# Two of four feature minima on GpSimd, and narrowing transfers issued in threes

### What is the reference?

```python
x = x + 0.5 * ffn(layernorm(x), ...)          # router, 8 experts, top 2, shared expert
x = x + attn(layernorm(x), ...)
x = x + 0.5 * ffn(layernorm(x), ...)          # the same weights again
# in attn, 16 heads of 64, 256 features each:
q, k, v = split(x @ w_qkv.T)
q_f = elu(einsum('bhnd,hdf->bhnf', q, proj)) + 1.0
k_f = elu(einsum('bhnd,hdf->bhnf', k, proj)) + 1.0
kv = einsum('bhnf,bhnd->bhfd', k_f, v)
attn = einsum('bhnf,bhfd->bhnd', q_f, kv) / (einsum('bhnf,bhf->bhn', q_f, k_sum) + EPS)
```

### What was edited?

The minima of tiles 1 and 3 go to GpSimd, which does them in order between its DMA issues. A head pair's three narrowing transfers are issued one behind the other, without a wait between them; ahead of them GpSimd waits until the three of the pair before have landed.

```diff
@@ heads(), feature(n) on VectorE
-                    v.wait_ge(*at("e", (n, q)))
-                    v.tensor_single_scalar(e, e, 1.0, ALU.min).then_inc(*up("emin", (n, q)))
+                    if q % 2 == 0:
+                        v.wait_ge(*at("e", (n, q)))
+                        v.tensor_single_scalar(e, e, 1.0, ALU.min).then_inc(*up("emin", (n, q)))
...
-                    v.wait_ge(*at("emin", (n, q)))
+                    v.wait_ge(*at("pmin" if q % 2 else "emin", (n, q)))
@@ narrow(n) on GpSimd
-            if n >= 2:
+            if n >= 21:
                 g.wait_ge(*at(f"narrow{n % 2}", n - 2))
@@ gpsimd
-        for i in range(1, 8):
+        for n in range(36):
+            for q in (1, 3):
+                if not (n >= 32 and q < 2 or n < 4 and q >= 2):
+                    g.wait_ge(*at("e", (n, q)))
+                    g.tensor_single_scalar(ee[q][:], ee[q][:], 1.0, ALU.min).then_inc(*up("pmin", (n, q)))
+            i = (n + 1) // 4
+            if n % 4 != 3 or i == 8 or i == 9:
+                continue
             g.wait_ge(*at("f_mm", (4 * i - 1, 3 if i > 1 else 1)))
             if i < 7:
                 pair_k(i + 1)
...
-            for n in range(3 * i - 3, 3 * i):
-                narrow(n)
+            if i > 1:
+                for k in range(2):
+                    g.wait_ge(*at(f"narrow{k}", 3 * i - 4 - (3 * i - 4 - k) % 2))
+            for k in range(3 * i - 3, 3 * i):
+                narrow(k)
```

### Where does the old version spend its time?

How to read it: one execution, slowest core, us unless ns; L and a number is a source line. 1 busy time by engine, 2 the same in 40 slices (tenths; PEclk the granted TensorE clock), 3 DMA queues, 4 the chain that set the end, 5 groups by cost and what they waited for, 6 DMA issues and landing times.

```text
span 2602.7 us, 34081 instructions; the slowest of 8 cores (2550.8 to 2602.7 us)
## 1 busy us (share of the span) xinstructions
PE 2122.8 (82%) x11172; PEld 1054.4 (41%) x11172; DVE 794.1 (31%) x1215; ACT 779.1 (30%) x883; POOL 442.3 (17%) x715
## 2 busy tenths in 40 slices
PE   6979979899472884677778999999999999999761
PEld 6735435344121331233343444444444544444320
DVE  4422213101324064688540211212034222300213
ACT  3215302121012464577433122222212531212020
POOL 3113100003406100000120111111011310000515
PEclk7689989999776897899798999999989999999895
DMA  9999885999997279998329367484436885778997
GB/s 229 178 177 261 177 203 165 183 300 184 306 329 244 60 117 115 122 118 122 65 49 185 90 109 167 89 166 102 113 114 231 245 266 173 231 236 293 288 361 231
DMA packets 158912, 481.21 MB, mean 185 GB/s; under 512 B 15424, under 2 KB 37712, under 8 KB 143840
## 3 DMA queue, kind: packets, MB, share of 16 engines
q0 software_dynamic: 52880, 266.68, 51.4%
q1 hardware_dynamic: 105872, 212.37, 24.6%
HBM read 483.40 MB, written 176.16 MB: 253 GB/s over the span
## 4 chain that ended last, share of the span: by engine, by line
PE 57%; DMA 22%; DVE 7%; issue 5%; ACT 3%; another core or an unknown queue 3%; POOL 2%; SPq 0%; DVEq 0%; POOLq 0%; ACTq 0%
PE PS L385 17%; PE PS L534 9%; PE PS L522 8%; DMA xps<-xq 7%; PE PS L319 7%; PE PK L265 3%; PE PS L341 3%; DMA st<-hss 3%; DMA os<-ob 3%; PE PS L406 2%; DMA xg<-xns,smap 2%; DMA sbs<-wsh 2%; DMA xq<-x 2%; DVE bst L565 1%
## 5 line engine op out<-in xcount | busy, mean ns | idle before, releaser
L385 PE MATMUL PS<-whole,st 128*128 x1872 | 452.6, 402 | 132.7 <-DMA st<-hss 91.9
L385 PEld LDWEIGHTS PS<-whole,st 128*128 128x128 bf16 x1872 | 190.1, 102 | 378.8 <-issue 198.6
L522 PE MATMUL PS<-yT,mw 128*128 128x512 bf16 x1024 | 233.7, 392 | 5.3 <-DMA mw<-w 4.1
L534 PE MATMUL PS<-mw,hM 128*128 128x512 bf16 x1024 | 237.9, 396 | 0.0
L319 PE MATMUL PS<-yT,ws 128*128 128x512 bf16 x1024 | 227.6, 383 | 2.7 <-DVE ct L650 2.7
L341 PE MATMUL PS<-ws,hT 128*128 128x512 bf16 x1024 | 223.6, 380 | 0.1
L967 ACT COPY ob<-PS 128x1024 f32<-128x1024 f32 x80 | 79.3, 992 | 444.4 <-PE PS L385 320.9
L421 PE MATMUL PK<-yT,wqk 128*128 128x512 bf16 x512 | 129.8, 399 | 34.4 <-DMA wqk<-wqk 33.7
L522 PEld LDWEIGHTS PS<-yT,mw 128*128 128x128 bf16 x1024 | 103.2, 101 | 133.6 <-issue 21.2
L385 PE MATMUL PS<-whole,xp 128*128 x624 | 155.2, 393 | 1.8 <-issue 0.6
L565 DVE BATCH_NORM_STATS2 bst<-PS 128x6 f32<-128x512 f32 x64 | 41.4, 689 | 377.4 <-PE PS L489 377.4
(11 more groups left out here) (158 smaller groups left out, 2362.9 us busy)
## 6 DMA issues: line engine op xcount, KB each, us to landing
st<-hss SPq DMA_DIRECT2D x76, 512.0 KB, 7.6
os<-ob SPq DMA_DIRECT2D x76, 512.0 KB, 6.5
whole<-wexp POOLq DMA_DIRECT2D x32, 1024.0 KB, 35.7
mw<-w POOLq DMA_DIRECT2D x32, 1024.0 KB, 15.9
wbs<-wexp POOLq DMA_DIRECT2D x32, 1024.0 KB, 19.3
whole<-wbs POOLq DMA_DIRECT2D x32, 1024.0 KB, 16.6
xss<-xp SPq DMA_DIRECT2D x38, 512.0 KB, 5.7
hss<-hq SPq DMA_DIRECT2D x76, 256.0 KB, 3.9
```

The lines of the kernel that those rows point to most:

```text
L385: mm = pe.matmul(ps[:, hs(half)], src[:, half, cs(kk)], whole[:, bass.ds(v - wa, 1024)].bitcast(BF16), start=(kk == 0), stop=(kk == 7))
L522: mm = pe.matmul(ps[:, hs(half)], mw1[g // 2 % 4][:, kk, cs(2 * (g % 2) + half)], yT[:, kk, ts(t)], start=(kk == 0), stop=(kk == 7))
L534: pe.matmul(ps[:, hs(half)], hM[:, fc, cs(q)], mw2[fc // 8][:, fc % 8, hs(half)], start=(fc == 0), stop=False)
```

### What were the times without the change?

| | |
|---|---|
| median of 3 runs | 2604.67 us (2597.12 to 2717.38) |
| profiled execution | 2604.71 us, span 2602.7 us (core 3) |
| spans of the eight cores | 2550.8 to 2602.7 us |
| busy: PE, DVE, ACT, POOL | 82%, 31%, 30%, 17% |
| granted TensorE clock, mean of core 3 | 0.900 |

### Did it help?

Run time went up by 2.6%.

| | before | after |
|---|---|---|
| median | 2605.6 us (4 runs, 2597.12 to 2717.38) | 2671.88 us (4 runs, 2665.67 to 2883.74) |
| ratio of after to before | | 1.0255, 95% interval 1.0229 to 1.0281 |
| profiled execution: spans of the cores | 2550.8 to 2602.7 us | 2609.3 to 2673.7 us |
| core 3: span | 2602.7 us | 2666.9 us |

The kernel is slower by 2.6%. The rows of before came from core 3, so core 3 is read here too; its span grew by 64.2 us. First the groups by line of the changed kernel on core 3 between 925 and 1340 us, the attention stage (columns as in the earlier trace rows). GpSimd and VectorE answer apart, so there are two fences.

The account below looks back on a forecast made before the run. VectorE and the DMA engines were taken as nearly full in the attention stage. Shorter steps, the hold at step 8 and the DMA queue at step 28 summed to about +2 us: 2606 us, range 2586 to 2628.

Parts of the forecast that it names:

- VectorE's relief: Attention stage: two minima of 0.42 us per step leave VectorE, 0.84 us of a step of 8.71 us; about half counted.
- I assume 1 to 1.5 us, hidden behind the VectorE work on the other tile: Attention steps: a minimum on GpSimd, priced by no row, takes 1 to 1.5 us, covered by VectorE's work.
- The step of 8.3 us: Attention stage: a step falls from 8.71 to 8.3 us, as about half of the 0.84 us saved is counted.
- the sum had them gain: Attention stage after the hold: sixteen steps to step 28 give back 6 us, the last eight 3 us.
- The hold was seen, and sized at 7 us: Step 8's second tile waits for the third transfer until 1042.01 us; step 12's comes at about 1076 instead of 1068.8 us.
- Replaced, not removed: Attention stage: the old wait for wqk, 33.7 us in all, gives way to GpSimd's new wait for three narrowing transfers.
- The DMA queue as the cap: Second tile of step 28 waits for transfer 17, until about 1216 us against 1208.15 before: 8 us late.
- The way to slower: GpSimd minimum over 2.5 us delays VectorE about 0.8 us each; 36 steps add 58 us, 2662 us; slower given 0.05.

### Why was the prediction wrong?

The forecast was 2606 us, no change, with VectorE's relief mostly taken by the DMA queue. The kernel took 2671.88 us, 1.0255 of before.

**The main cause.** GpSimd needs 2.78 us for a minimum that VectorE does in 0.42 us, and it does its minima (tiles 1 and 3 of the four of a step) in its own order, behind its waits for transfers. VectorE therefore stood 121.8 us waiting for GpSimd ahead of key tiles: 51.5 us in one piece, "the hold", while GpSimd stood at the new wait for three transfers, and some 2.3 us in each of the other steps. Cutting both (half of each minimum back on VectorE, no wait for transfers in front of the minima) brought the kernel to 1.0027 of the kernel before; taking away that wait alone left 1.0142; with the narrowing transfers in threes but all minima on VectorE it was 0.9979. The halved minimum alone left 1.0175 (1.0090 to 1.0260), which by itself does not tell it from the changed kernel; its worth shows with the wait gone too (1.0142 to 1.0027) and in the attention stage. There, on the mean of the cores, the change added 59 us (324.6 to 383.6); without the wait 25 of them came back, with the halved minimum 21, with both 47.

**The step that failed first: "I assume 1 to 1.5 us, hidden behind the VectorE work on the other tile".** Both halves were wrong. The time was 2.78 us. And the cover was small: GpSimd can start tile 1's minimum only when ScalarE has finished its exponential, 0.6 us before VectorE is through with tile 0. To lose nothing, GpSimd would have to be done in about the 0.6 us of cover plus the 0.4 us that VectorE needed itself, an estimate from these rows. With the work halved to 1.54 us VectorE still waited mostly 0.56 us a step and the step was 8.9 us, at full clock, against 8.7 before. The step of 8.3 us that the sum counted on was not reached on core 3 in any run; in the changed kernel it was mostly 10.3 us. Steps 12 to 35 lost 28 us, where the sum had them gain.

**The hold was seen, and sized at 7 us; it was 31.** The forecast had GpSimd's wait for the third transfer hold tile 1 of step 8, and step 12 come 7 us late for it. The place was right: tile 1 of step 8 forecast not before 1042 us, measured at 1044.6. Two terms were off. Step 12 of the kernel before was counted back from step 25 with the late 8.71 us a step, which gave 1068.8 us; it was at 1059.5, as the thirteen steps between took 9.4 us on average. And in the changed kernel step 12 came at 1090.9 us and not at 1076: step 8 was 2.6 us later than 1042, and the four steps from there took 46.3 us instead of 33. So 7 + 9 + 15 = 31 us; with the wait alone taken away, 29 us of steps 0 to 12 came back. "Replaced, not removed" was the right idea of the old wait for `wqk`, but not an even trade: without the hold four steps run before that wait, with it they run after.

**The DMA queue as the cap** (step 28 held until a transfer landed near 1216 us) never came into play: behind the hold GpSimd waited for no transfer in the stage any more on core 3, and the queue's share fell from 1.02 to about 0.6 to 0.8. The longer steps alone did not empty the queue, the hold had a part in it: with steps as long and no hold the share was still 1.03 from 1100 to 1140 us. Issuing in threes by itself cost nothing (0.9979, interval 0.9945 to 1.0013).

**The way to slower** was named with the right mechanism (a minimum of over 2.5 us, 2662 us), 10 us from the result, and given 5 in 100. An operation whose time no row showed was the most uncertain term of the sum; it should have had a wide range of its own, and a far larger chance. That its 2662 us came so near is in part luck: it put all of 58 us on the slower step and nothing on the hold, while the kernel without the hold was slower by 1.4%, some 37 us. It charged both tiles 0.8 us, while in the trace tile 1 costs VectorE 2.2 us and tile 3 mostly 0.2 us, because the query tiles' minimum has more time in front of it; and eight of the 36 steps have two tiles and not four.

Left open: why the steps of a kernel with the halved minimum took 10.3 us on some cores, at a granted clock of 0.83, and 8.9 on others, at 1.00; and what moving only the query tiles' minimum would do.

### What carries over to other kernels?

Work moved to an idle engine is free only if that engine finishes before the consumer is ready: read from the timeline when the input is there and when the consumer could start, and price the operation on that engine before trusting the move. An in-order engine that issues transfers should not carry work of the critical loop behind waits for them; a wait that costs nothing there (65 us of it in the kernel without GpSimd's minima) can hold up the loop as soon as somebody waits for the next thing in the queue: here VectorE stood still for 51.5 us, and the wait taken away gave back 29 us of the first twelve steps. And do not date an earlier step by the pace of later ones when the timeline shows it.

### What did the runs show of the hardware?

GpSimd's minimum with a constant, bf16 in and out, took 2.78 us for 128x1024 (changed kernel) and 1.54 us for 128x512 (with the minimum halved): about 2.4 ns a column and 0.3 us besides, an estimate from the two sizes. VectorE took 0.42 and 0.28 us (the shortest), about 0.27 ns a column. The Trainium skill, "GPSIMD Engine Reference", section 4.1 (Engine selection), calls operations with one input "roughly line-rate" on GpSimd; its best-case 1.8 cycles an element (section 3.1) at 1.2 GHz would make 1.54 us of 1024 columns, an estimate from that page. The measured 2.78 us is longer by four fifths, and it decides.

VectorE's own minima became longer beside GpSimd's: 0.49 us on average against 0.42. On core 3 of the changed kernel the 30 of 64 that met no GpSimd minimum took at most 0.43 us. The 16 that began 0.17 to 0.79 us after a GpSimd minimum all ended about 1.32 us after its start, whenever they had begun (0.52 to 1.14 us long); of the 13 that began 0.93 us or more after it all but one took 0.42 us. The exception, at 1045.73 us, took 1.77 us. The remaining five began up to 0.09 us before a GpSimd minimum and took 0.43 us; there GpSimd's took 2.96 to 3.04 us and not 2.76. The Trainium skill, "GPSIMD Engine Reference", section 8 (Key points), says that GpSimd shares its SBUF interfaces with VectorE and contends with some of its instructions there; the trace fits that, but no run here shows the cause.

The hold was not equal on all cores: GpSimd stood 50 to 53 us at it on cores 0, 3, 5 and 7, and 31 to 34 us on the other four, and the spans fell into the same two sets, 2651.1 to 2673.7 and 2609.3 to 2619.1 us. The first set came to tile 1 of step 0 later, at 930 to 936 us against 910 to 916; why stays open.
